# Graph-convolution layers with bounded scores: no row maxima, and delta's transpose from a transposed adjacency input

### What does this kernel compute?

```python
u = jnp.einsum('bid,bjd->bij', h, h) / temper          # temper = sqrt(384)
a = jax.nn.softmax(u, axis=-1)
delta = a * adjacency_matrix
attn = delta / (jnp.sum(delta, axis=-1, keepdims=True) + 1e-10)
hl = h @ wl.T + b_l
hs = h @ ws.T + b_s
hr = h @ wr.T + b_r
diag_a = jnp.diagonal(attn, axis1=1, axis2=2)
ctx = jnp.einsum('bij,bjd->bid', attn * upper, hl) + diag_a[..., None] * hs \
    + jnp.einsum('bij,bjd->bid', attn * lower, hr)
mean = ctx.mean(-1, keepdims=True)
var = ctx.var(-1, keepdims=True)
o = (ctx - mean) / jnp.sqrt(var + LN_EPS) * g + beta
return (jax.nn.relu(o), None)
```

### Which lines change?

In layers marked `bounded` (L0 and the first inner layer of L3) the exponentials are taken without subtracting the row maxima, which makes the matrix of exponentials symmetric. The transpose of delta is then the same exponentials times the transposed adjacency, square by square: it is no longer made by TensorE, and the second inner layer of L3 keeps the old way. The transposed adjacency `adj_t` is a new input, written when the inputs are laid out; each pass loads 128 x 512 elements of it. GpSimd makes an upper and a lower masked copy of its two diagonal squares ahead of the pass, and VectorE multiplies with these. Besides, some steps change places in the engines' orders: x is loaded one pass further ahead, VectorE's statistics of the graph after the next come before the last projection tile is stored, and GpSimd's power for them before the scaling of the rows.

```diff
@@ SyncE
+            def load_adjt(b):
+                if b >= bounded:
+                    return
+                wait(sp, dt_stored, 3 * b)
+                sp.dma_start(adjt_sb[:], rows(adj_t, b % graphs)).then_inc(adjt_loaded, 16)
...
+            load_front(2)
...
             for b in range(total):
-                if b + 2 < total and of(b + 2).norm:
-                    load_front(b + 2)
-                elif b + 2 == total and following < len(handover.sources):
+                if b + 1 < total:
+                    load_adj(b + 1)
+                load_adjt(b + 1)
+                if b + 3 < total and of(b + 3).norm:
+                    load_front(b + 3)
+                elif b + 3 == total and following < len(handover.sources):
...
-                if b + 1 < total:
-                    load_adj(b + 1)
@@ GpSimd
+            def mask_adjt(b):
+                if b >= bounded:
+                    return
+                pool.wait_ge(adjt_loaded, 16 * b + 16)
+                wait(pool, dt_stored, 3 * b)
+                for to, mask in ((adjt_upper, upper), (adjt_lower, lower)):
+                    pool.tensor_tensor(to[:], squares(adjt_sb)[:, 0:4:3], mask[:], ALU.mult).then_inc(adjt_masked, 1)
...
+            mask_adjt(0)
             for b in range(total):
...
                 split_proj(b, 3)
+                if b + 2 <= total:
+                    pre_power(b + 2)
                 if b > 0:
                     scale_rows(b - 1)
                     shift_rows(b - 1)
-                if b + 2 <= total:
-                    pre_power(b + 2)
                 post_power(b)
+                mask_adjt(b + 1)
@@ ScalarE
             def exponentials(b):
-                act.wait_ge(max_steps, 2 * b + 2)
                 wait(act, denom_steps, 2 * b)
+                if of(b).bounded:
+                    act.wait_ge(u_ready, b + 1)
+                else:
+                    act.wait_ge(max_steps, 2 * (b - bounded) + 2)
+                wait(act, dt_stored, 3 * b)
                 for t in range(RT):
-                    nc.scalar.activation(exp_sb[:, t], u_ps[:, t], ACT.Exp, bias=neg_max[:, t:t + 1], scale=scale,
+                    nc.scalar.activation(exp_sb[:, t], u_ps[:, t], ACT.Exp,
+                                         bias=0.0 if of(b).bounded else neg_max[:, t:t + 1], scale=scale,
                                          accum_out=exp_sum[:, t:t + 1]).then_inc(exp_made, 1)
@@ VectorE
             def maxima(b):
+                if of(b).bounded:
+                    return
...
             def store_dt(b):
-                dve.wait_ge(dt_ready, b + 1)
+                if of(b).bounded:
+                    dve.wait_ge(exp_made, 2 * b + 2)
+                    dve.wait_ge(adjt_masked, 2 * b + 2)
+                    wait(dve, dt_split, b)
+                    exp = squares(exp_sb)
+                    nc.vector.tensor_tensor(delta_t[:, 0], exp[:, 0:4:3], adjt_upper[:], ALU.mult).then_inc(dt_stored, 1)
+                    nc.vector.tensor_tensor(delta_t[:, 1], exp[:, 0:4:3], adjt_lower[:], ALU.mult).then_inc(dt_stored, 1)
+                    nc.vector.tensor_tensor(delta_t[:, 2], exp[:, 1:3], squares(adjt_sb)[:, 1:3],
+                                            ALU.mult).then_inc(dt_stored, 1)
+                    return
+                dve.wait_ge(dt_ready, b - bounded + 1)
...
                 for n in range(3, 3 * RT):
+                    if n == 5 and b + 2 <= total:
+                        pre_norm(b + 2)
                     store_proj(b, n)
-                if b + 2 <= total:
-                    pre_norm(b + 2)
@@ TensorE
             def transpose_delta(b):
+                if of(b).bounded:
+                    return
...
-                    for n, (m, of) in enumerate(((0, t), (1, t), (t, 1 - t))):
-                        terms = split_terms((delta_t_hi[:, n, t], proj_hi[:, m, of]),
-                                            (delta_t_lo[:, n, t], proj_lo[:, m, of]))
+                    off = 1 - t if of(b).bounded else t
+                    for n, (at, m, tile) in enumerate(((t, 0, t), (t, 1, t), (off, t, 1 - t))):
+                        terms = split_terms((delta_t_hi[:, n, at], proj_hi[:, m, tile]),
+                                            (delta_t_lo[:, n, at], proj_lo[:, m, tile]))
```

More of the change, by code:

```diff
@@ L48 @@
 UNIT_FOLDS, GRAPH_FOLDS = 3, 5
-Layer = namedtuple("Layer", "index src biases gamma beta residual dst norm")
+Layer = namedtuple("Layer", "index src biases gamma beta residual dst norm bounded")
 def wait(eng, sem, value):
@@ L236, in wait_out_free, with digcn_stage @@
             eng.wait_ge(self.stored[layer], 16 * b)
-def digcn_stage(nc, tag, graphs, layers, adj, weights, handover, following):
+def digcn_stage(nc, tag, graphs, layers, adj, adj_t, weights, handover, following):
     scale = float(D) ** -0.5
@@ L246, in digcn_stage @@
     total = graphs * len(layers)
+    bounded = graphs * sum(layer.bounded for layer in layers)
     def of(b):
@@ L255, in wait_residual, with squares @@
         eng.wait_ge(sems[b % 2], 16 * (b % graphs // 2 + 1))
+    def squares(tensor):
+        return tensor[:].rearrange("p t (s n) -> p (t s) n", n=P)
     def loaded_rows(b):
@@ L287, in digcn_stage @@
         delta = sb("delta", [P, RT, NODES])
+        adjt_sb = sb("adjt", [P, RT, NODES])
+        adjt_upper = sb("adjt_upper", [P, RT, P])
+        adjt_lower = sb("adjt_lower", [P, RT, P])
         diag_junk = sb("diag_junk", [P, RT, P])
@@ L337, in digcn_stage @@
         adj_loaded = sem("adj_loaded")
+        adjt_loaded = sem("adjt_loaded")
+        adjt_masked = sem("adjt_masked")
         res_loaded = [sem(f"res_loaded{n}") for n in range(2)]
@@ L407, in _ @@
                 weights.load(sp, 0)
+            load_adjt(0)
             for k, layer in enumerate(layers):
@@ L502, in _ @@
             pre_power(1)
+            pool.wait_ge(consts_made, n_consts)
+            mask_adjt(0)
             for b in range(total):
@@ L614, in maxima @@
             def maxima(b):
+                if of(b).bounded:
+                    return
                 dve.wait_ge(u_ready, b + 1)
                 nc.vector.tensor_reduce(row_max[:], u_ps[:], AX, ALU.max).then_inc(max_steps, 1)
-                dve.wait_ge(max_steps, 2 * b + 1)
+                dve.wait_ge(max_steps, 2 * (b - bounded) + 1)
                 nc.vector.tensor_scalar(neg_max[:], row_max[:], -scale, None, ALU.mult).then_inc(max_steps, 1)
@@ L1821, in program @@
     graphs = ins["x"].shape[0]
-    x, adj = ins["x"], ins["adj"]
+    x, adj, adj_t = ins["x"], ins["adj"], ins["adj_t"]
     def between(name):
@@ L1841, in program @@
         digcn_stage(nc, "l0", graphs, [Layer(0, x, g("L0", "b_left", "b_self", "b_right"), *g("L0", "gamma", "beta"),
-                                             residual=x, dst=x1, norm=True)], adj, weights, handover, 1)
+                                             residual=x, dst=x1, norm=True, bounded=True)], adj, adj_t, weights, handover, 1)
         bq, bk, bv, beta = g("L1", "bq", "bk", "bv", "beta")
@@ L1849, in program @@
                     [Layer(3 + n, src, [w[n] for w in g("L3", "bl", "bs", "br")],
-                           *[w[n] for w in g("L3", "ln_w", "ln_b")], residual=residual, dst=dst, norm=n == 0)
+                           *[w[n] for w in g("L3", "ln_w", "ln_b")], residual=residual, dst=dst, norm=n == 0, bounded=n == 0)
                      for n, (src, dst, residual) in enumerate(((x3, h1, None), (h1, out, x3)))],
-                    adj, weights, handover, 5)
+                    adj, adj_t, weights, handover, 5)
 TURNED = ("L0_gnn_W_left", "L0_gnn_W_self", "L0_gnn_W_right", "L2_gnn_Wq", "L2_gnn_Wk", "L2_gnn_Wv", "L2_gnn_Wo",
@@ L1873, in lay_out @@
         arrays[name] = np.ascontiguousarray(a).reshape(a.shape or (1,))
+    arrays["adj_t"] = np.ascontiguousarray(np.swapaxes(arrays["adj"], -1, -2))
     return arrays
```

### Where does the old version spend its time?

One profiled execution on the slowest core, in us unless ns is written; L12 is line 12 of the kernel. 1 busy time (PEld: TensorE's weight loads), 2 busy tenths in 40 slices (PEclk: granted clock), 3 DMA queues, 4 the chain that ended last, 5 costly groups with the idle time before them and its releaser, 6 DMA issues. The chain is left out here.

```text
span 3116.4 us, 75437 instructions
## 1 busy us (share of the span) xinstructions
PE 3037.7 (97%) x24768; PEld 2803.5 (90%) x24768; DVE 2411.0 (77%) x8059; ACT 1984.4 (64%) x5779; POOL 1987.7 (64%) x2261
## 2 busy tenths in 40 slices
PE   8999998999999999799999999989999999999998
PEld 8999997788888887688888888879999999999998
DVE  6888887788888887677777777767778777777777
ACT  4444443898988988788888888854444443333333
POOL 5777776334444343577777777757777776666665
PEclk9999999999999999899999999989999999999999
DMA  4222222677777776555555555542222222222222
GB/s 136 94 94 88 86 88 90 227 252 251 251 248 249 253 251 236 195 200 202 206 205 202 207 200 200 202 158 63 69 68 68 69 63 76 88 94 94 93 94 77
DMA packets 303411, 474.29 MB, mean 152 GB/s; under 512 B 24496, under 2 KB 196784, under 8 KB 303024
## 3 DMA queue, kind: packets, MB, share of 16 engines
q1 hardware_dynamic: 303024, 469.47, 44.7%
HBM read 168.17 MB, written 75.50 MB: 78 GB/s over the span
## 5 line engine op out<-in xcount | busy, mean ns | idle before, releaser
L1289 ACT ACTIVATE l_probs<-l_neg_scores,l_neg_max 128x256 f32<-128x256 f32 x1536 | 766.8, 505 | 9.5 <-DVE l_neg_max L1467 5.4
L1467 DVE CUSTOM_DVE_ANT_0 l_neg_scores<-l_s_ps,l_sbias 128x256 f32<-128x256 f32 x1536 | 568.8, 419 | 137.6 <-PE l_s_ps L1668 137.6
L492 POOL TENSOR_TENSOR l_proj_lo<-l_proj,l_proj_hi 128x384 fp32r<-128x384 f32 x384 | 399.7, 1041 | 293.2 <-ACT l_proj_hi L557 293.1
L673 DVE TENSOR_TENSOR l_proj<-l_proj_ps,l_bias 128x384 f32<-128x384 f32 x576 | 319.3, 554 | 209.9 <-PE l_proj_ps L790 206.5
L790 PE MATMUL l_proj_ps<-l_w_hi,l_ht_hi 128*128 128x384 f32 x1728 | 403.5, 341 | 0.0
L790 PE MATMUL l_proj_ps<-l_w_lo,l_ht_hi 128*128 128x384 f32 x1728 | 393.0, 335 | 0.0
L790 PE MATMUL l_proj_ps<-l_w_hi,l_ht_lo 128*128 128x384 f32 x1728 | 392.9, 334 | 0.0
L1680 PEld LDWEIGHTS l_m_ps<-l_ident_r,l_probs_r 128*128 128x128 f32 x3072 | 299.1, 141 | 50.6 <-issue 36.8
L1477 DVE COPY l_probs_t<-l_m_ps 128x512 f32<-128x512 f32 x448 | 301.7, 685 | 55.1 <-PE l_m_ps L1680 50.8
L557 ACT CAST l_proj_hi<-l_proj 128x384 fp32r<-128x384 f32 x384 | 196.3, 511 | 230.9 <-DVE l_proj L673 230.9
L1680 PE MATMUL l_m_ps<-l_ident_r,l_probs_r 128*128 128x128 f32 x3072 | 332.0, 247 | 3.8 <-DMA l_probs_r<-l_probs 3.8
(11 more groups left out here) (149 smaller groups left out, 7526.7 us busy)
## 6 DMA issues: line engine op xcount, KB each, us to landing
l_probs_r<-l_probs SPq DMA_DIRECT2D x768, 256.0 KB, 2.7
graph_adj<-in_adj SPq DMA_DIRECT2D x160, 256.0 KB, 4.4
graph_x<-x SPq DMA_DIRECT2D x96, 384.0 KB, 3.9
x<-graph_out SPq DMA_DIRECT2D x95, 384.0 KB, 3.3
l_res<-x SPq DMA_DIRECT2D x64, 384.0 KB, 4.2
l_h_r<-graph_h SPq DMA_DIRECT2D x62, 384.0 KB, 3.1
graph_x<-in_x SPq DMA_DIRECT2D x32, 384.0 KB, 4.4
l_res<-in_x SPq DMA_DIRECT2D x32, 384.0 KB, 3.8
```

The lines of the kernel that those rows point to most:

```text
L492: pool.tensor_tensor(proj_lo[:, m, t], proj[:, m, t], proj_hi[:, m, t].bitcast(F32), ALU.subtract).then_inc(proj_split, 1)
L673: nc.vector.tensor_tensor(proj[:, m, t], proj_ps[n % 2][:, 0:D], bias[:, b // graphs * mats + ORDER[m]], ALU.add).then_inc(proj_stored, 1)
L1289: nc.scalar.activation(probs[u % 2][:, n, t], neg_scores[u % 2][:, n, t], ACT.Exp, bias=neg_max[b % 2][:, head, t:t + 1], scale=-1.0, accu ...
L1467: nc.vector.tensor_tensor_reduce(neg_scores[u % 2][:, n, t], s_ps[n][:, t], sbias[b % 2][:, t], -scale, LARGE, ALU.add, ALU.min, neg_max[b ...
```

### What were the times without the change?

| | before |
|---|---|
| median of 3 runs | 3120.89 us (3118.87 to 3122.04) |
| the profiled execution, time and span | 3118.07 us, span 3116.4 us |
| granted TensorE clock, mean | 0.989 |
| PE (TensorE matmul) busy | 3037.7 us, 97% |
| DVE (VectorE) busy | 2411.0 us, 77% |
| ACT (ScalarE) busy | 1984.4 us, 64% |
| POOL (GpSimd) busy | 1987.7 us, 64% |

### Did it help?

The edit cost 3.2% of the run time.

The changed kernel takes 3220.24 us (median; 3218.75 to 3222.92) beside 3121.18 us for the kernel before (4 runs each), 99 us more: ratio 1.032, 95% interval 1.0302 to 1.0337. It is slower, where the prediction had it 40 us faster.

The account below looks back on a forecast made before the run. The prediction took TensorE to bound the graph-convolution passes; removing delta's transposes would save 64 x 0.63 = 40 us, with no cost from VectorE, GpSimd's masks or added loads, giving 3081 us, range 3073 to 3095, chance of faster 0.92.

Parts of the forecast that it names:

- TensorE sets the pass, and what leaves its queue leaves the time: Both graph-convolution stages, 64 of 96 passes: TensorE, busy throughout, sets the time; removing delta's four transposes a pass shortens it.
- 0.63 us a pass, 40 us in all: Steps across delta's transposes on TensorE: 1.67 us instead of 1.04 us, so 0.63 us won in each of 64 passes.
- VectorE loses the maxima and is not harmed by SBUF inputs: VectorE drops the row maxima and multiplies as often as before, from SBUF instead of PSUM; no harm expected.
- The masks fit in GpSimd's idle time: Two 128x256 masks add 1.2 to 1.3 us a pass; GpSimd's busy time of about 13.3 stays under 15.3 us.
- The strongest way to a slower kernel, 3204 us: If GpSimd's idle time is all unfillable waiting, each pass grows by the masks' 1.3 us; chance of slower 0.04.

### Why was the prediction wrong?

The main cause of the 99 us: the new masks on GpSimd, and the row scaling and shifting that was moved behind the pre-norm's power in GpSimd's order, run at the same time as VectorE's short post-norm instructions with two inputs in SBUF (post_sq, post_scale and post_shift, on 128x2 elements, steps of the layer norm on the context), which then wait inside themselves until GpSimd's instruction ends. They took 910, 686 and 655 ns instead of 161 each, on the chain from the end of a pass's context to the store of the next projection tiles, for which TensorE waits. With the masks made for one graph alone and left out for the others the kernel took 3156.7 us instead of 3220.24; with GpSimd's old order as well 3119.48 us, the time of before. With GpSimd's work unchanged and one input of each of these instructions put in PSUM (for which VectorE makes a second copy of two inverse sums), they fell to 160 ns, and the kernel took 3168.81 us. It did not come back to the time of before, since other instructions of VectorE then met GpSimd's: in L0, post_var took 530 ns instead of 170, and graph_out, the one that writes the layer's output, 1450 instead of 943.

The Trainium skill, "SBUF — State Buffer", sections "SBUF: two separate sides" and "Who interferes with whom", states this: VectorE reads its second SBUF input through a port that it shares with GpSimd, whoever starts first holds it for the whole instruction, and an instruction with at most one SBUF input does not contend, outside the modes in which VectorE uses both of its ports, which a tensor_scalar can enter. The traces agree for GpSimd's instructions on 128x256 elements and more (910 ns against 160 ns with one input moved to PSUM). post_var, which waited with one SBUF input, is such a tensor_scalar; that it ran in such a mode is not shown.

Point by point:

- *TensorE sets the pass, and what leaves its queue leaves the time.* This step failed first. A TensorE that is busy 200 of 200 us was read as one that waits for nobody. But in one L0 pass of the kernel before, VectorE's store of the second projection tile began at 260.92 us and ended at about 261.47; TensorE's next projection began at 261.52. The transposes, from 261.05 us, lay in a hole in which TensorE had to wait for that store anyway. With the transposes alone left out of the kernel before, an L0 pass took 15.94 us, against 15.93 with them.
- *0.63 us a pass, 40 us in all.* Of 64 passes only the 32 of the first inner layer of L3 had something to give, up to 0.47 us each (15.76 to 15.29 us); the kernel before without transposes gained about 12 us. The term was sized from one L0 pass, where it was worth nothing.
- *VectorE loses the maxima and is not harmed by SBUF inputs.* The first half brought nothing, the second failed. The maxima ran while VectorE would have waited for GpSimd's power; without them, masks and order undone, VectorE waited 1.0 us a pass for that power. And inputs moved from PSUM to SBUF expose an instruction to GpSimd: the first multiplication of delta's transpose took 1108 ns where the one that read PSUM took 407. That wait is not what cost the 99 us: with masks and order undone it stayed, 1107 ns in L0, and the kernel was back at the time of before.
- *The masks fit in GpSimd's idle time.* As a sum this was right: they took 0.74 us each, 1.47 us a pass (1.2 to 1.3 estimated), GpSimd still idled 1.1 us between the masks and its next subtraction, and 44 of 200 us in all. It was the wrong question. Their cost fell on VectorE, three of whose short instructions could not run beside GpSimd's.
- *The strongest way to a slower kernel, 3204 us.* The time was near, the mechanism was not: GpSimd's own delay was blamed. With GpSimd's work left as it was, the kernel got 51 us faster by moving VectorE's inputs. In the changed kernel GpSimd was not late: its post-norm power waited 0.50 us a pass for VectorE. Only with the inputs moved did its new order show, as post_scale still started 0.37 us later after the scores than before, behind that power.
- *The order of the steps.* The swap of GpSimd's pre-norm power with the row scaling was not priced at all. It puts the 1.85 us row shift beside post_sq, and the power for the post-norm behind that; undoing it, with the masks already left out, took 37 us off.

The trace of before held the warning: in L0 VectorE's delta multiplications (two SBUF inputs, 128x256) took 0.42 us and 1.23 us by turns, the slow one beside GpSimd's subtraction, while the projection stores with one input in PSUM took 0.55 us whatever GpSimd did. VectorE first, then GpSimd:

```profile
259.42 0.42 DVE L655 CUSTOM_DVE_ANT_0 l_delta<-l_exp,graph_adj 128x256 f32<-128x256 f32 x1
...
259.76 1.23 DVE L655 CUSTOM_DVE_ANT_0 l_delta<-l_exp,graph_adj 128x256 f32<-128x256 f32 x1
```

```profile
259.63 1.08 POOL L492 TENSOR_TENSOR l_proj_lo<-l_proj,l_proj_hi 128x384 fp32r<-128x384 f32 x1 [1.94 <-ACT l_proj_hi L557]
```

Left open: the added loads and the earlier pre-norm statistics were not tried alone; the run without masks and with GpSimd's old order keeps both and took 3119.48 us, which leaves little room for them, though its L0 passes are still 0.17 us longer than before. Also not tried were the masks with GpSimd's old order, and a place for the masks where no short VectorE instruction meets them.

### What carries over to other kernels?

Where VectorE's and GpSimd's timelines overlap, price a new GpSimd instruction by which VectorE instruction with two SBUF inputs, or TENSOR_SCALAR from SBUF to SBUF, it will meet, and whether that one is on the path; free time on GpSimd says nothing of it. A mean that doubles between equal shapes, or a tiny instruction of 700 ns whose end falls on the end of a GpSimd instruction, was a wait and not work here. An engine that shows no idle time can still be paced by another: compare the start of what follows the removed work with the end of the store that it needs, in every stage that the change touches.

### What did the runs show of the hardware that was not expected?

- Moving a 128x2 input of a VectorE instruction from SBUF to PSUM took it from 910 to 160 ns beside an unchanged GpSimd: what counted was the place of the inputs, not their size.
- One SBUF input is no safeguard for every instruction: with those inputs moved, post_var, a TENSOR_SCALAR on 128x2 elements, took 530 ns instead of 170 and ended within 0.04 us of GpSimd's row shift in all 25 passes of two stretches (200 to 400 and 2300 to 2500 us). The batch norm statistics beside the same row shift, also with one SBUF input, kept their 0.55 us.
- Not every GpSimd instruction blocks for as long as the profile shows it. In the kernel before, post_sq ran in 0.16 us from 256.35 us, within the span of GpSimd's 128x2 power, 255.92 to 256.63 us. There the measurement differs from the Trainium skill's rule ("SBUF — State Buffer", "SBUF: two separate sides") that the port is held for the whole instruction, and it decides, with the reserve that spans on GpSimd are rough:

```profile
256.35 0.16 DVE L638 TENSOR_TENSOR l_post_sq<-l_post_mv,l_inv 128x2 f32<-128x2 f32 x1
```

```profile
255.92 0.71 POOL L461 TENSOR_TENSOR l_pre_rstd<-l_pre_var,l_minus_half 128x2 f32<-128x2 f32 x1
```

- The wait goes the other way too: GpSimd's subtraction of 128x384 took 1.20 us in the changed kernel where it began during VectorE's multiplications for delta's transpose, and 1.01 us where it began ahead of them. With VectorE's small inputs moved to PSUM, one that began 0.75 us ahead of the end of graph_out took 1.61 us.
